# A mixture-of-experts tower on one core: the shared expert split into 384 and 320 rows instead of 352 and 352

**Profile.** The page is one execution under the profiler, slowest core; times in us unless marked ns, Lnnn a source line. Parts: engine busy times, 40 slices in busy tenths (PEclk is TensorE's granted clock), DMA queues, the critical chain, the costliest instruction groups (busy, mean ns, idle before and its releaser), DMA issues.

```text
span 1470.2 us, 37442 instructions
## 1 busy us (share of the span) xinstructions
PE 1387.5 (94%) x14256; PEld 1132.0 (77%) x14256; DVE 1120.9 (76%) x2218; ACT 871.2 (59%) x1501; POOL 402.9 (27%) x471
## 2 busy tenths in 40 slices
PE   6788889999999998999999999999999999999998
PEld 1222147777777777999999998998989889999997
DVE  4577868999999985886458778777777787677776
ACT  4788857777778784333336666665666565433331
POOL 6600074444444422022111111111111110144343
PEclk9999999999999999999999999999999999999999
DMA  9999952222222212211126777777777777434366
GB/s 342 393 393 421 407 131 66 70 65 75 75 65 73 77 46 87 105 43 43 43 83 200 269 238 267 250 255 270 247 255 254 246 249 240 154 133 143 128 216 212
DMA packets 77905, 269.41 MB, mean 183 GB/s; under 512 B 9696, under 2 KB 10336, under 8 KB 71392
## 3 DMA queue, kind: packets, MB, share of 16 engines
q1 hardware_dynamic: 61360, 223.88, 41.9%
q0 software_dynamic: 16432, 44.05, 11.4%
HBM read 224.12 MB, written 43.78 MB: 182 GB/s over the span
## 4 chain that ended last, share of the span: by engine, by line
PE 33%; DVE 10%; issue 8%; ACT 7%; DMA 2%; DVEq 0%; POOL 0%; ACTq 0%; SPq 0%; POOLq 0%
PE up_ps L582 5%; PE up_ps L584 5%; PE up_ps L583 5%; PE down_ps L583 4%; PE down_ps L584 4%; PE down_ps L582 3%; DVE w_split L1789 3%; ACT w_split L1707 3%; DMA w_stage<-packed 2%; DVE h L1931 1%; PE S L584 1%; PE S L583 1%; PE S L582 1%; PE S L603 1%; ACT h_hi L1730 1%
## 5 line engine op out<-in xcount | busy, mean ns | idle before, releaser
L582 PE MATMUL up_ps<-xT_hi,w_split 128*128 128x256 f32 x1008 | 290.1, 288 | 11.4 <-DVE h L1950 10.1
L584 PE MATMUL up_ps<-xT_hi,w_split 128*128 128x256 f32 x1008 | 286.7, 284 | 0.0
L583 PE MATMUL up_ps<-xT_lo,w_split 128*128 128x256 f32 x1008 | 286.5, 284 | 0.0
L1730 ACT ACTIVATE h_hi<-h 128x256 fp32r<-128x256 f32 (+1 forms) x192 | 80.2, 418 | 269.5 <-DVE h L1931 209.7
L582 PEld LDWEIGHTS up_ps<-xT_hi,w_split 128*128 128x128 f32 x1008 | 194.3, 193 | 14.6 <-issue 12.0
L583 PEld LDWEIGHTS up_ps<-xT_lo,w_split 128*128 128x128 f32 x1008 | 194.5, 193 | 1.3
L584 PEld LDWEIGHTS up_ps<-xT_hi,w_split 128*128 128x128 f32 x1008 | 194.4, 193 | 0.0
L1675 POOL DMA_INDIRECT xr<-x_rows,slot_tokens x71 | 76.1, 1071 | 422.8 <-PE S L2094 378.3
L1707 ACT ACTIVATE w_split<-w_stage 128x1408 fp32r<-128x1408 f32 (+1 forms) x120 | 165.6, 1410 | 23.2 <-DMA w_stage<-packed 21.5
L582 PE MATMUL down_ps<-w_split,h_hi 128*128 128x512 f32 (+1 forms) x405 | 159.8, 395 | 2.8 <-DVE H L1909 2.8
L584 PE MATMUL down_ps<-w_split,h_lo 128*128 128x512 f32 (+1 forms) x405 | 161.0, 398 | 0.0
(11 more groups left out here) (329 smaller groups left out, 3371.7 us busy)
## 6 DMA issues: line engine op xcount, KB each, us to landing
W<-table SPq DMA_DIRECT2D x48, 1280.0 KB, 10.1
w_stage<-packed SPq DMA_DIRECT2D x80, 704.0 KB, 5.4
w_stage<-packed SPq DMA_DIRECT2D x40, 768.0 KB, 4.4
slot_rows<-y_rows SPq DMA_DIRECT2D x32, 512.0 KB, 3.1
xr<-x_turned SPq DMA_DIRECT2D x31, 512.0 KB, 3.7
x_rows<-x SPq DMA_DIRECT2D x32, 256.0 KB, 2.0
x_turned<-x2T SPq DMA_DIRECT2D x32, 256.0 KB, 3.8
out<-H SPq DMA_DIRECT2D x32, 256.0 KB
```

The costliest lines, as they stand in the source:

```text
L582: pe.matmul(out, a_hi, b_hi, start=first, stop=False)
L583: pe.matmul(out, a_hi, b_lo, start=False, stop=False)
L584: return pe.matmul(out, a_lo, b_hi, start=False, stop=last)
L1730: act.activation(h_hi[odd][0:f, j, :], h[0:f, j, :], ACT.Copy).then_inc(h_hi_done, 1)
```

**Timings so far.**

| | us |
|---|---|
| median of 3 runs | 1471.88 (1471.57 to 1474.48) |
| the profiled execution, its time | 1472.76 |
| the profiled execution, its span | 1470.2 |
| TensorE (PE) busy | 1387.5 (94%), 14256 matmuls |
| VectorE (DVE) busy | 1120.9 (76%) |
| ScalarE (ACT) busy | 871.2 (59%) |
| GpSimd (POOL) busy | 402.9 (27%) |
| 256-column matmuls of L582, L583, L584 into `up_ps` | 290.1, 286.5, 286.7 (1008 each) |
| 512-column matmuls of L582, L583, L584 into `down_ps` | 159.8, 160.7, 161.0 (405 recorded each) |

**Reference program.**

```python
h = tok(x)                                   # embedding, low-rank part, column norms: (32, 128, 512)
h = h + attn(layernorm(h))                   # 16 heads, quantized activations and weights
h = h + ffn(layernorm(h))

def ffn(x):                                  # D = 512, F = 352, E = 8, K = 2, FS = 704
    shared = (silu(x @ Wsg.T) * (x @ Wsu.T)) @ Wsd.T          # Wsg, Wsu: (704, 512), Wsd: (512, 704)
    top2, idx = top_k(softmax(x @ Wr.T), 2)
    routed = sum over the two experts of top2 * ((silu(x @ Wg[e].T) * (x @ Wu[e].T)) @ Wd[e].T)
    return routed + shared
```

**Patch.** The shared expert's 704 rows are split 384 + 320. A blocks have three whole row tiles (24 matmuls in the last up tile where 20 stood), C blocks tiles of 128, 128 and 64 (12 matmuls in the last up tile). In C the low part of the last 64 rows of `h` is written to partitions 64 to 127 of `h_hi`, and the down weights of these rows stand there twice, so that two matmuls of 512 columns serve where three did. The first weights are larger (`w_split0` and `w_stage` grow), the low part of the last down tile of A is made by GpSimd at the start of the expert stage, and small tables move into tiles that are free at that time.

```diff
+FIRST_F, SECOND_F = 384, 320
+FIRST_TILES = ((0, 128), (128, 128), (256, 128))
+SECOND_TILES = ((0, 128), (128, 128), (256, 64))
...
             def up_lo(k):
                 pool.wait_ge(first.w_hi_done[k // 2], 1)
-                pool.tensor_tensor(first_w.up_lo[:, k, :], staged_up[:, k, 0:BOTH_FROM], first_w.up_hi[:, k, 0:BOTH_FROM].bitcast(F32),
-                                   ALU.subtract).then_inc(first.w_lo_done[k // 2], 1)
-
-            def narrow_lo(piece):
...
+                pool.tensor_tensor(first_w.up_lo[:, k, :], staged_up[:, k, :], first_w.up_hi[:, k, :].bitcast(F32),
+                                   ALU.subtract).then_inc(first.w_lo_done[k // 2], 1 + k % 2)
...
-                        up_tail(pe, S[:, 2, :], first_w, first.xT_hi[0], first.xT_lo[0]).then_inc(first.up_done, 1)
+                        first_up_half(2, 0)
+                        first_up_half(2, 1).then_inc(first.up_done, 1)
...
+            pool.wait_ge(w_hi_done[2], 1)
+            pool.tensor_tensor(down_lo_tail[:, :], w_stage[:, FIRST_PACKED - D:], first_w.down_hi[:, 2 * D:].bitcast(F32), ALU.subtract).then_inc(w_lo_done[2], 1)
...
-            def gate_full(n, odd, before_last=None):
+            def gate_full(n, odd, kind, before_last=None):
...
+                    elif kind == "A":
+                        dve.tensor_tensor(h[:, j, :], act_g[:, j, :], banks[j][:, BLOCK:2 * BLOCK], ALU.mult).then_inc(h_done, 2)
+                    elif kind == "C":
+                        dve.tensor_tensor(h[0:f, j, :], act_g[0:f, j, :], banks[j][f:2 * f, 0:BLOCK], ALU.mult).then_inc(h_done, 2)
                     else:
...
-                    dve.tensor_tensor(h_lo[odd][0:f, j, :], h[0:f, j, :], h_hi[odd][0:f, j, :].bitcast(F32), ALU.subtract).then_inc(h_lo_done, 1)
+                    lo = h_hi[odd][f:2 * f, j, :] if kind == "C" and j == 2 else h_lo[odd][0:f, j, :]
+                    dve.tensor_tensor(lo, h[0:f, j, :], h_hi[odd][0:f, j, :].bitcast(F32), ALU.subtract).then_inc(h_lo_done, 1)
...
-                up_tail(pe, up_ps[2], weights[buffer], xT_hi[odd], xT_lo[odd]).then_inc(up_done, 1)
+                if kind == "B":
+                    mm = up_tail(pe, up_ps[2], w_all, xT_hi[odd], xT_lo[odd])
+                else:
+                    for half in range(2 if kind == "A" else 1):
+                        mm = up_tile_half(pe, up_ps[2][:, half * BLOCK:(half + 1) * BLOCK], w_all, xT_hi[odd], xT_lo[odd], (4 + half) * P)
+                mm.then_inc(up_done, 1)
...
+                        down_lo = down_lo_tail[:, :] if kind == "A" and j == 2 else w_all.down_lo[0:f, c:c + D]
+                        if kind == "C" and j == 2:
+                            pe.matmul(down_ps[r][:, :], h_hi[odd][0:f, j, r * P:(r + 1) * P], down_lo, start=False, stop=False)
+                            mm = pe.matmul(down_ps[r][:, :], h_hi[odd][:, j, r * P:(r + 1) * P], w_all.down_hi[:, c:c + D], start=False, stop=True)
+                        else:
+                            mm = product_of_three(pe, down_ps[r][:, :], h_hi[odd][0:f, j, r * P:(r + 1) * P], h_lo[odd][0:f, j, r * P:(r + 1) * P],
+                                       w_all.down_hi[0:f, c:c + D], down_lo, j == 0, j == 2)
```

More of the change, by code:

```diff
@@ L559 @@
 PACKED = UP_COLS + DOWN_COLS
+FIRST_F, SECOND_F = 384, 320
+FIRST_TILES = ((0, 128), (128, 128), (256, 128))
+SECOND_TILES = ((0, 128), (128, 128), (256, 64))
+FIRST_UP_COLS = KT * 2 * FIRST_F
+FIRST_PACKED = FIRST_UP_COLS + DOWN_COLS
 LO_STEPS = (3, 3, 3)
@@ L577, in __init__ @@
         self.down_lo = w[:, 2 * UP_COLS + DOWN_COLS:2 * PACKED]
+class FirstWeights:
+    def __init__(self, w):
+        self.up_all = w[:, 0:2 * FIRST_UP_COLS].rearrange("p (k c) -> p k c", k=KT)
+        self.up_hi = self.up_all[:, :, 0:2 * FIRST_F]
+        self.up_lo = self.up_all[:, :, 2 * FIRST_F:4 * FIRST_F]
+        self.down_hi = w[:, 2 * FIRST_UP_COLS:2 * FIRST_UP_COLS + DOWN_COLS]
+        self.down_lo = w[:, 2 * FIRST_UP_COLS + DOWN_COLS:2 * FIRST_PACKED - D]
 def product_of_three(pe, out, a_hi, a_lo, b_hi, b_lo, first, last):
@@ L617, in __init__ @@
         self.S = ctx.enter_context(nc.psum_tensor("S", [P, GROUPS, 512], F32))
-        self.w_split = sb("w_split0", [P, 2 * PACKED], F32R)
+        self.w_split = sb("w_split0", [P, 2 * FIRST_PACKED - D], F32R)
         self.xr = sb("xr0", [P, 2, D])
@@ L636, in __init__, with attend @@
         self.next = self.i + 1
-def attend(nc, first, W, y, z2, table, packed, w_stage, router_t, x2_dram, x2T_dram, H, rows_i, h_in, wT, w_scale, w_inv, S_bc, w_rounded, w_step, lora_done, lora_free, ident, ones, gate_values, gate_experts):
+def attend(nc, first, W, y, z2, table, packed_first, w_stage, router_t, x2_dram, x2T_dram, H, rows_i, h_in, wT, w_scale, w_inv, S_bc, w_rounded, w_step, lora_done, lora_free, ident, ones, gate_values, gate_experts):
     with ExitStack() as ctx:
@@ L718, in attend @@
         second_rows = QT_all[:, :, :, :].rearrange("p r k t -> p r (k t)")
-        first_w = Weights(first.w_split)
+        first_w = FirstWeights(first.w_split)
         def by_row(xr):
@@ L727, in attend @@
         rows_of = (by_row(first.xr[:, :, :]), by_row(second_rows))
-        staged_up = w_stage[:, 0:UP_COLS].rearrange("p (k c) -> p k c", k=KT)
+        staged_up = w_stage[:, 0:FIRST_UP_COLS].rearrange("p (k c) -> p k c", k=KT)
         def down_part(v, j):
@@ L780, in _ @@
             sp.dma_start(wr[:, :, 0:EXPERTS], router_t.rearrange("(k p) e -> p k e", p=P)).then_inc(w_in, 16)
-            sp.dma_start(w_stage[:, :], packed[EXPERTS]).then_inc(stage_in, 16)
+            sp.dma_start(w_stage[:, :], packed_first).then_inc(stage_in, 16)
             def body(ahead3, ahead2, ahead1, now, back1, back2, back3, back4):
@@ L848, in up_lo @@
                 pool.wait_ge(first.w_hi_done[k // 2], 1)
-                pool.tensor_tensor(first_w.up_lo[:, k, :], staged_up[:, k, 0:BOTH_FROM], first_w.up_hi[:, k, 0:BOTH_FROM].bitcast(F32),
-                                   ALU.subtract).then_inc(first.w_lo_done[k // 2], 1)
-            def narrow_lo(piece):
-                k = slice(2 * piece, 2 * piece + 2)
-                pool.tensor_tensor(first_w.up_narrow[:, k, 2 * NARROW:], staged_up[:, k, BOTH_FROM:2 * ROUTED_F],
-                                   first_w.up_hi[:, k, BOTH_FROM:].bitcast(F32), ALU.subtract).then_inc(first.w_lo_done[piece], 1)
+                pool.tensor_tensor(first_w.up_lo[:, k, :], staged_up[:, k, :], first_w.up_hi[:, k, :].bitcast(F32),
+                                   ALU.subtract).then_inc(first.w_lo_done[k // 2], 1 + k % 2)
             def down_lo(j):
                 pool.wait_ge(first.w_hi_done[2], 1)
-                pool.tensor_tensor(down_part(first_w.down_lo, j), down_part(w_stage[:, UP_COLS:PACKED], j), down_part(first_w.down_hi, j).bitcast(F32),
+                pool.tensor_tensor(down_part(first_w.down_lo, j), down_part(w_stage[:, FIRST_UP_COLS:], j), down_part(first_w.down_hi, j).bitcast(F32),
                                    ALU.subtract).then_inc(first.w_lo_done[2], 1)
@@ L866, in first_lo @@
                     up_lo(1)
-                elif i == SEQS - 6:
-                    narrow_lo(0)
                 elif i == SEQS - 5:
@@ L871, in first_lo @@
                     up_lo(3)
-                elif i == SEQS - 4:
-                    narrow_lo(1)
                 elif i == SEQS - 2:
@@ L876, in first_lo @@
                     down_lo(1)
-                elif i == SEQS - 1:
-                    down_lo(2)
             unrolled(body)
@@ L906, in first_hi @@
                 elif 0 <= j < len(F_TILES):
-                    hi = act.activation(down_part(first_w.down_hi, j), down_part(w_stage[:, UP_COLS:PACKED], j), ACT.Copy)
+                    hi = act.activation(down_part(first_w.down_hi, j), down_part(w_stage[:, FIRST_UP_COLS:], j), ACT.Copy)
                     if j == len(F_TILES) - 1:
@@ L1415, in experts @@
             at_tile = slot_marks[:, SETS * P:].rearrange("p (n c) -> p n c", n=SETS)
+        first_w = FirstWeights(first.w_split)
         weights = [Weights(first.w_split), Weights(sb("w_split1", [P, 2 * PACKED], F32R))]
+        down_lo_tail = sb("down_lo_tail", [P, D], F32R)
         def staged(piece):
@@ L1434, in experts @@
         lane = sb("lane", [P, 1])
[L1435 to L1438, removed]
+        slot_tokens = ones[:, 0:SLOT_TILES].bitcast(I32)
+        block_expert = ones[:, SLOT_TILES:SLOT_TILES + ROUTED_BLOCKS].bitcast(I32)
         def early(tile, start, a, b, dt=F32):
@@ L1452, in experts @@
         upto = early(comb[1], 2 * SE, E, SEQS)
-        zeros = early(comb[1], 3 * SE, E, SEQS)
+        zeros = early(comb[1], 3 * SE, 1, SEQS)[:, 0, :]
+        row_no = early(comb[1], 3 * SE + SEQS, 1, P)[:, 0, :]
+        seq_no = early(comb[1], 3 * SE + SEQS + P, 1, SETS)[:, 0, :]
         block_no = early(y, 0, ROUTED_BLOCKS, E)
@@ L1467, in experts @@
         table_lo = early(y, 896, 1, SLOT_TILES)
-        below = sb("below", [P, P])
```

(88 more changed lines are left out.)

**Outcome.** Change in run time: -0.44%.

| | before | after |
|---|---|---|
| median of 20 runs, us | 1475.30 (1470.44 to 1485.39) | 1468.13 (1463.98 to 1474.18) |
| ratio, 95% interval | | 0.9956 (0.9941 to 0.9971) |
| profiled execution: time / span, us | 1472.76 / 1470.2 | 1470.24 / 1467.9 |
| matmuls | 14256 | 14160 |

The kernel became faster by 0.44%, about 6.5 us, where 1459 us (12.9 us less than the 1471.88 known then) was forecast and 1466 was the top of the range. Part of the distance lies in the kernel before: its median over 20 runs is 1475.30, 3.4 us above the 1471.88 of the three runs known then. By the ratio alone, 0.9956 of 1471.88 is 1465.4; the change itself gave about half of what was forecast.

What follows compares the result with a forecast made beforehand. TensorE was taken to bound the kernel where the change acts: A +8.2 us and C -22.4 us sum to -14.2 (1457.7), with about 1.5 us of waits giving 1459 us, 8 in 10 between 1455 and 1466.

Steps and rivals of the forecast that it cites:

- TensorE bounds both shared stages, so issues count: First (A) and second (C) shared blocks: TensorE busy 79.16 of 80 and 100.00 of 100 us; each issue moves the end.
- The last up tile of the first shared blocks (A) costs 0.51 us more a block, +8.2 in all: Last row tile in A: 2.37 us becomes two full halves, 24 x 0.120 = 2.88, times 16 blocks.
- C's last up tile costs 0.93 us less a block: Last row tile in second shared blocks: 2.37 us becomes one half of 12 issues, 1.44 us.
- drops from 18 to 16 issues, 0.47 less: Down product of each C block: two fewer 512-column matmuls at 0.233 us between starts, 0.47 us less.
- the 22.4 expected from C: Second shared blocks: 0.93 us from the up product plus 0.47 from the down product, 1.40 times 16, -22.4 us.
- TensorE would wait for VectorE once or twice in C, about 1.5 us: Second shared blocks: VectorE starts C behind because of weight split and first combines; TensorE waits about 1.5 us in all.
- VectorE would be busy about 8.1 of 10.7 us in a C block: C block: VectorE loses three operations of 0.42 us, from 9.3 of 12.1 us, staying below the shorter period.
- The strongest way to slower: Combine, gather and split set C's period at 12.1 us; only A's surcharge is left, 1480 us; chance of slower 0.04.
- The small moves on GpSimd: GpSimd: one subtraction later and wider ones, claimed to lie beside its idle time; no size given.
- -14.2 from issues: Both shared stages: A's +8.2 us and C's -22.4 us sum to -14.2 us, 1457.7 us before waits.

**Why the prediction was wrong on the size.**

The main cause is a matmul over 64 rows (its stationary operand has 64) among matmuls over 128. In every down product of the second shared blocks (C) the change puts a matmul over 64 rows of `h_hi` between matmuls over 128 rows, once for each of the block's two row tiles of tokens. Each such place costs 0.37 to 0.40 us, so 16 blocks lose 12 to 13 us. With the 64-row matmul widened to 128 rows and nothing else changed the kernel took 1453.19 us against 1467.13 for the changed kernel beside it: ratios to the kernel before of 0.9874 (0.9841 to 0.9907) and 0.9951 (0.9931 to 0.9970). A C block then took 10.84 us instead of 11.65.

Point by point:

- *TensorE bounds both shared stages, so issues count.* Right. It is 100.00 of 100 us busy in C before, after and with the 64-row matmul widened to 128 rows, and the block took the sum of its issue distances each time: 12.31, 11.65 and 10.84 us.
- *The last up tile of the first shared blocks (A) costs 0.51 us more a block, +8.2 in all.* The issues are as forecast: 24 take 2.88 us. From the second block to the first routed one the stage grew by 5.2 us rather than 7.7 (15 x 0.51). The prediction left out that A's down product would get cheaper: with three 128-row tiles it takes 4.11 us instead of 4.19, 1.3 us in 16 blocks. And a wait for VectorE that put 1.0 us between two starts at 632 us is gone (80.00 of 80 us busy from 620 to 700 us instead of 79.16). The two make 2.3 of the 2.4.
- *C's last up tile costs 0.93 us less a block.* Right: 12 issues in 1.44 us.
- *The down product "drops from 18 to 16 issues, 0.47 less".* This is the step that failed. It took the distance of 0.233 us, read between tiles of 128 and 96 rows, for one of 64 rows as well. The down product went from 4.19 to 4.46 us, 0.27 more instead of 0.47 less, and 0.74 x 16 = 11.8 us of the 22.4 expected from C were lost. The kernel before has 96-row tiles in its down products at full pace, and no 64-row tile, so its trace could not show this price.
- *TensorE would wait for VectorE once or twice in C, about 1.5 us.* Hardly. The list of waits of the changed kernel shows one wait for VectorE from 1240 us to the end, of 2.3 us, at the last down product, which the prediction had left as it was (2.8 before). A second profiled execution has one more, of 0.6 us, at the up product of the first C block. Even with blocks of 10.84 us only the last one is there, of 2.4.
- *VectorE would be busy about 8.1 of 10.7 us in a C block, where it was busy 9.3 of 12.1.* Its own work came out as forecast, 68.46% of 11.65 = 8.0 us. The periods were misread: the starts of the same matmul in two blocks of the kernel before are 12.31 us apart, not 12.1, and 1.40 less is 10.9. The total doesn't rest on this.
- *The strongest way to slower: the chain of combine, gather and split holds a C block at its old 12.1 us.* It did not come: in the kernel with 10.84 us blocks VectorE was busy 73.67 of 100 us in C, and TensorE did not wait for it in that stretch.
- *The small moves on GpSimd lie beside its idle time.* Nothing speaks against it: the list of TensorE's waits from 255 to 820 us names GpSimd neither before nor after.

The errors partly cancelled, and that was luck. The forecast of -12.7 us (-14.2 from issues, +1.5 from waits) with the 11.8 us lost in C's down product is -0.9; the 2.4 us that A cost less and the 1.5 us of waits that did not come bring it to about -5, beside the measured -6.5. Where the 64-row matmul was widened, the kernel took 18.6 us less than the kernel before by the ratio (13.7 to 23.4), beside the 14.2 that the issues alone were forecast to give.

At a change between 128 and 64 rows the weight load starts late, and each change costs about 0.19 us. The Trainium skill, page "TensorEngine Tiling (Array Packing)", lists 64 rows as a mode of its own in the section "Available Configurations", and its section "Key Properties" says that "Changing tiling mode (not just tile) drains the TensorE". The late load and the lost time agree with that rule on rows; no row of the trace names a mode, so that this is the reason is not shown. The Trainium skill, page "TensorEngine Tiling (Array Packing)", section "Available Configurations", lists 128 rows by 64 columns as another mode. There the trace shows no such price: in the last up tile of the kernel before, stationary tiles of 64 and of 128 columns alternate (`128*64` and `128*128`), and starts are 0.11 to 0.12 us apart, like those between tiles of 128 columns (0.120):

```profile
1330.15 0.28 PE L600 MATMUL S<-xT_lo,w_split 128*64 128x256 f32 x1
1330.27 0.28 PE L603 MATMUL S<-xT_hi,w_split 128*128 128x256 f32 x1
1330.39 0.28 PE L600 MATMUL S<-xT_lo,w_split 128*64 128x256 f32 x1
```

What stays uncertain is the outer size. One pair of profiled executions, without the parts whose code is the same (+2.0 us ahead of 255 us, -0.6 in the routed blocks), gives about -4 us; the runs say -6.5, interval -8.7 to -4.3. The time ahead of the expert stage varies from execution to execution: the kernel with the widened matmul and the changed kernel beside it have the same code up to there, and their second up product starts at 580.3 and 585.4 us. The block times in C do not vary so.

**What to carry to other kernels.**

Count a matmul by the distance of starts that the trace shows for its own shape beside its own neighbours; here a tile with fewer contraction rows was no cheaper, and one of 64 rows among 128 was dearer. Where a remainder of 64 rows is left, fill both operands to 128 rows: here with low times low parts, which add to the result (1453.19 us against 1467.13). Zeros should do the same, but weren't tried. Or put the 64-row matmuls side by side: three in a row paid the surplus once. "100% busy" with fewer matmuls in the same stretch (646 where there were 703, and 706 with the matmul widened) and less weight-load time (85.48 us where there were 93.56) is the sign to look at the single distances.

**What the hardware showed.**

In these kernels (operands of type fp32r, 512 columns moving, full granted clock) a change between 128 or 96 rows and 64 rows costs about 0.19 us (the matmul at the change starts 0.10 late, and so does the one behind it), whichever way it goes: 0.37 to 0.40 us for one place, whether one or three matmuls of 64 rows stand in it. 96 beside 128 rows costs next to nothing: a down product of 18 matmuls, 6 of them over 96 rows, takes 4.19 us, and one with all over 128 rows 4.11. In matmuls with 256 columns moving, stationary tiles of 64 columns beside 128 cost nothing (0.11 to 0.12 us apart). The load of 64 rows is no longer than others (0.18 us); it starts late. Whether 32 rows behave like 64 wasn't tried.
